# A DLRM interaction tower: ids spread two groups ahead, ten tables looked up by one-hot matmuls, transposes distributed

### Which function is being tuned?

```python
e = jnp.stack([tbl_0[ids[:, 0]], ..., tbl_25[ids[:, 25]]], axis=1)      # 512 x 26 x 128, f32
all_vecs = jnp.concatenate([dense[:, None, :], e], axis=1)              # 512 x 27 x 128
interactions = jnp.einsum('bnd,bmd->bnm', all_vecs, all_vecs)
rows, cols = np.triu_indices(27, k=1)
z = jnp.concatenate([dense, interactions[:, rows, cols]], axis=1)
h = jnp.concatenate([z, dense], axis=1)                                 # 512 x 607
h = jnp.maximum(h @ W_top1 + b_top1, 0.0)                               # 607 x 512
h = jnp.maximum(h @ W_top2 + b_top2, 0.0)                               # 512 x 256
y = h @ W_top3                                                          # 256 x 1
```

### Which lines change?

- Field 5 leaves the one-hot lookups and becomes a gathered table, so the last hot group has one table and ten tables are looked up; 16 tables are gathered. The dense vector leaves the first unit for a slot of its own.
- The dense vectors of all four tiles are transposed by four matmuls after the first lookup, and ScalarE moves them with two copies.
- The ids of group p + 2 are spread after the lookup of group p; those of group 1 are spread inside the first filler.
- VectorE takes all four rests of group 1 ahead of its one-hots.
- Units 6 and 7 are transposed before the dot products of tile 0; later units are transposed one by one between the layers instead of several in a row. The second filler is 12 instead of 8.
- The copies of the dot products are signalled in halves, and most come ahead of the first layer's ReLUs.

```diff
--- before.py
+++ after.py
@@ -5,11 +5,12 @@
 P = 128
 SLOTS = 30
 
-HOT_GROUPS = [[1], [0, 9], [12, 16], [17, 19], [22, 25], [4, 5]]
+HOT_GROUPS = [[1], [0, 9], [12, 16], [17, 19], [22, 25], [4]]
 HOT_SLOTS = [29, 20, 10, 22, 24, 26]
 SLOT_COPIES = {29: 0, 20: 1, 10: 28}
-UNITS = [[None, 2, 3, 6], [7, 8, 10, 11], [13, 14, 15, 18], [20, 21, 23, 24]]
+UNITS = [[2, 3, 5, 6], [7, 8, 10, 11], [13, 14, 15, 18], [20, 21, 23, 24]]
 UNIT_SLOTS = [2, 6, 12, 16]
+DENSE_SLOT = 27
 
 QUAD = 32
 CHUNKS = 4
@@ -27,7 +28,8 @@
             at[slot + i] = f + 1
     for fields, slot in zip(UNITS, UNIT_SLOTS):
         for i, f in enumerate(fields):
-            at[slot + i] = 0 if f is None else f + 1
+            at[slot + i] = f + 1
+    at[DENSE_SLOT] = 0
     for slot, copy in SLOT_COPIES.items():
         at[copy] = at[slot]
     return [at[s] for s in range(SLOTS)]
@@ -68,7 +70,7 @@
     NG = len(HOT_GROUPS)
     PC = [tables[g[0]].shape[0] // RP for g in HOT_GROUPS]
     assert all(tables[f].shape[0] == RP * PC[p] for p, g in enumerate(HOT_GROUPS) for f in g)
-    assert len(HOT_GROUPS[0]) == 1 and all(len(g) == 2 for g in HOT_GROUPS[1:])
+    assert len(HOT_GROUPS[0]) == 1 and all(len(g) <= 2 for g in HOT_GROUPS[1:])
     KINDS = sorted(set(PC))
     ROW_AT = {pc: sum(KINDS[:i]) for i, pc in enumerate(KINDS)}
     TABLES_TO = [sum(len(g) for g in HOT_GROUPS[:p + 1]) for p in range(NG)]
@@ -80,10 +82,11 @@
         SLOT_AT.append(SLOT_AT[-1] + (PC[p] // 2 if p == 0 else PC[p]))
         BUILT_TO.append(sum(PC[:p + 1]))
 
+    LEFT, RIGHT = (0, 1), (2, 3)
     NU = len(UNITS)
-    COLD = [f for unit in UNITS for f in unit if f is not None]
+    COLD = [f for unit in UNITS for f in unit]
     assert sorted(COLD + [f for g in HOT_GROUPS for f in g]) == list(range(F))
-    UNITS_AFTER = [[], [0], [1, 2], [3], [4, 5], []]
+    UNITS_AFTER = [[], [0], [1, 2], [3], [4, 5], [6, 7]]
     DVE_UNITS = (9, 11, 13, 15)
 
     def moved_by_dve(s):
@@ -168,7 +171,8 @@
         ids_spread = sem("ids_spread")
         ids_moved = sem("ids_moved")
         still_ready = sem("still_ready")
-        denseT_ready = sem("denseT_ready")
+        dense_transposed = sem("dense_transposed")
+        dense_moved = sem("dense_moved")
         first_in = [sem(f"first_in{h}") for h in range(2)]
         table_in = [sem(f"table_in{j}") for j in range(NT)]
         w1_in = sem("w1_in")
@@ -217,14 +221,14 @@
             a = j % 2 * COLS + first - COL0
             return own[:, a:a + (CHUNKS - 1) * step + 1:step, :]
 
-        def gram_main(copy, t, j):
-            for g in range(4):
+        def gram_main(copy, t, j, quads):
+            for g in quads:
                 last = copy(gram[QUAD * g:QUAD * g + SLOTS, t % 2, :, bass.ts(j, QUAD)],
                             gram_columns(j, SUFFIX_COLUMNS[g], SLOTS))
             return last
 
-        def gram_over(copy, t, j):
-            for g in range(4):
+        def gram_over(copy, t, j, quads):
+            for g in quads:
                 rows = SUFFIX_FROM[g]
                 last = copy(gram[QUAD * g:QUAD * g + rows, t % 2, :, bass.ts(j, QUAD)],
                             gram_columns(j, PREFIX_COLUMNS[g], rows))
@@ -285,11 +289,10 @@
                     if t >= 2:
                         pool.wait_ge(transposed, NU * (t - 2) + k + 1)
                     for f in UNITS[k]:
-                        if f is not None:
-                            nc.gpsimd.indirect_dma_start(
-                                vecs[:, t % 2, COLD.index(f), :], None, tables[f],
-                                bass.IndirectOffsetOnAxis(ap=idx[:, t, f:f + 1].bitcast(mybir.dt.uint32), axis=0),
-                            ).then_inc(gathered[k][t % 2], 16)
+                        nc.gpsimd.indirect_dma_start(
+                            vecs[:, t % 2, COLD.index(f), :], None, tables[f],
+                            bass.IndirectOffsetOnAxis(ap=idx[:, t, f:f + 1].bitcast(mybir.dt.uint32), axis=0),
+                        ).then_inc(gathered[k][t % 2], 16)
 
         @block.tensor
         def _(pe):
@@ -327,7 +330,7 @@
                         pe.wait_ge(hi_ready, 2 * TABLES_TO[p])
                         pe.wait_ge(lo_ready, 2 * TABLES_TO[p])
                     hot = one_hot[:, (SLOT_AT[p] + c) % RING]
-                    for i in range(2):
+                    for i in range(len(HOT_GROUPS[p])):
                         for part in (hi, lo):
                             last = nc.tensor.matmul(ps_big[:, 2 * (p % 2) + i, :], part_of(part, p, i, c),
                                                     hot[:, i, :], start=(c == 0 and part is hi),
@@ -336,21 +339,26 @@
                         last.then_inc(one_hot_used, 1)
                 last.then_inc(group_sums, 1)
 
+            def transpose_dense():
+                pe.wait_ge(dense_in, 16)
+                for t in range(TILES):
+                    last = nc.tensor.matmul(ps_t[1][:, t, :], dense_s[:, t, :], ident[:], start=True, stop=True,
+                                            is_transpose=True)
+                last.then_inc(dense_transposed, 1)
+
             def transpose_unit(s):
                 t, k = divmod(s, NU)
-                n = len([f for f in UNITS[k] if f is not None])
-                pe.wait_ge(gathered[k][t % 2], 16 * n * (t // 2 + 1))
-                if n < 4:
-                    pe.wait_ge(dense_in, 16)
+                pe.wait_ge(gathered[k][t % 2], 16 * len(UNITS[k]) * (t // 2 + 1))
+                if s == 1:
+                    pe.wait_ge(dense_moved, 1)
                 if s >= 2:
                     if s - 2 in DVE_UNITS:
                         pe.wait_ge(xT_dve, moved_by_dve(s - 1))
                     else:
                         pe.wait_ge(xT_act, moved_by_act(s - 1))
                 for i, f in enumerate(UNITS[k]):
-                    src = dense_s[:, t, :] if f is None else vecs[:, t % 2, COLD.index(f), :]
-                    last = nc.tensor.matmul(ps_t[s % 2][:, i, :], src, ident[:], start=True, stop=True,
-                                            is_transpose=True)
+                    last = nc.tensor.matmul(ps_t[s % 2][:, i, :], vecs[:, t % 2, COLD.index(f), :], ident[:],
+                                            start=True, stop=True, is_transpose=True)
                 last.then_inc(transposed, 1)
 
             def dot_products(t):
@@ -381,7 +389,7 @@
                     pe.wait_ge(w1_in, 48)
                 pe.wait_ge(gram_dve, t + 1)
                 pe.wait_ge(gram_act, t + 1)
-                pe.wait_ge(denseT_ready, t + 1)
+                pe.wait_ge(dense_moved, 1)
                 dense_x = denseT[:, t, :]
                 for o in range(OC1):
                     if o >= 2:
@@ -422,32 +430,36 @@
             pe.wait_ge(ident_ready, 1)
             pe.wait_ge(still_ready, 1)
             spread_ids(0)
-            stay_warm(ps_t[1], 8)
+            stay_warm(ps_t[1], 3)
+            spread_ids(1)
+            stay_warm(ps_t[1], 5)
             look_up_first()
-            spread_ids(1)
+            spread_ids(2)
+            transpose_dense()
             for p in range(1, NG):
                 look_up(p)
-                if p + 1 < NG:
-                    spread_ids(p + 1)
+                if p + 2 < NG:
+                    spread_ids(p + 2)
                 for s in UNITS_AFTER[p]:
                     transpose_unit(s)
             dot_products(0)
-            transpose_unit(6)
-            transpose_unit(7)
             transpose_unit(8)
-            stay_warm(ps_m[0], 8)
+            transpose_unit(9)
+            stay_warm(ps_m[0], 12)
             dot_products(1)
             layer1(0)
+            transpose_unit(10)
             layer2(0)
-            for s in range(9, 12):
-                transpose_unit(s)
+            transpose_unit(11)
             layer3(0)
             dot_products(2)
             layer1(1)
+            transpose_unit(12)
             layer2(1)
-            for s in range(12, 16):
-                transpose_unit(s)
+            transpose_unit(13)
             layer3(1)
+            transpose_unit(14)
+            transpose_unit(15)
             dot_products(3)
             layer1(2)
             layer2(2)
@@ -475,7 +487,8 @@
                         dve.wait_ge(group_sums, full)
                     else:
                         wait(dve, one_hot_used, used - full)
-                    dst, src = one_hot[:, n % RING], ids_b[:, p % 2]
+                    two = len(HOT_GROUPS[p])
+                    dst, src = one_hot[:, n % RING, 0:two], ids_b[:, p % 2, 0:two]
                 nc.vector.tensor_scalar(dst, src, row, None, ALU.is_equal).then_inc(one_hot_ready, 1)
 
             def take_lo(p, i, half):
@@ -490,13 +503,13 @@
                 dve.wait_ge(transposed, s + 1)
                 move_unit(copy, s).then_inc(xT_dve, 1)
 
-            def take_main(t, j):
+            def take_main(t, j, quads):
                 dve.wait_ge(dots, t + 1)
```

(123 more changed lines are left out.)

### What does the profiler show before the change?

One profiled execution on the slowest core, in us unless ns is written; L12 is line 12 of the kernel. 1 busy time (PEld: TensorE's weight loads), 2 busy tenths in 40 slices (PEclk: granted clock), 3 DMA queues, 4 the chain that ended last, 5 costly groups with the idle time before them and its releaser, 6 DMA issues.

```text
span 164.4 us, 2586 instructions
## 1 busy us (share of the span) xinstructions
PE 120.1 (73%) x1047; PEld 101.3 (62%) x1047; DVE 75.8 (46%) x165; ACT 56.2 (34%) x136; POOL 64.0 (39%) x68
## 2 busy tenths in 40 slices
PE   2991399319951995099808998549995997699794
PEld 1970278117821783088506787449994996599592
DVE  3845930494039501970099520640177059227311
ACT  3407000740067004900394002680077038325510
POOL 4887777777776720064175600476000000000000
PEclk9999659965997589858995799987999999999999
DMA  4999999929822110001011100011000000000000
GB/s 131 239 247 268 268 256 243 220 58 333 261 65 57 41 34 0 0 16 48 2 32 36 48 0 0 20 48 48 20 0 4 4 0 0 0 4 4 0 0 0
DMA packets 6267, 12.55 MB, mean 76 GB/s; under 512 B 2760, under 2 KB 3272, under 8 KB 6128
## 3 DMA queue, kind: packets, MB, share of 16 engines
q1 hardware_dynamic: 4160, 8.12, 19.0%
q0 software_dynamic: 1920, 3.94, 9.4%
q10 hardware_dynamic: 176, 0.34, 0.7%
HBM read 12.39 MB, written 0.00 MB: 75 GB/s over the span
## 4 chain that ended last, share of the span: by engine, by line
PE 65%; ACT 15%; DVE 14%; issue 3%; DMA 1%; ACTq 0%
PE ps_big L332 31%; PE ps_big L372 10%; PE ps_m L393 8%; DVE one_hot L479 5%; DVE lo L486 5%; ACT table_mem L229 4%; PE ps_big L315 3%; PE ps_t L352 3%; ACT hi L600 3%; PE ps_m L391 3%; PE ps_m L303 2%; PE ps_t L420 2%; PE ps_m L420 2%; ACT table_mem L222 2%; ACT ids_b L622 2%
## 5 line engine op out<-in xcount | busy, mean ns | idle before, releaser
L289 POOL DMA_INDIRECT vecs<-in_tbl,idx x60 | 63.2, 1053 | 49.6 <-PE ps_t L352 32.5
L479 DVE TENSOR_SCALAR one_hot<-ids_b,row_no 125x1024 fp32r<-125x1024 f32 (+1 forms) x52 | 34.6, 695 | 43.8 <-ACT ids_b L622 40.8
L332 PE MATMUL ps_big<-one_hot,hi 125*128 125x512 f32 x84 | 40.5, 482 | 13.0 <-DVE lo L486 13.0
L332 PE MATMUL ps_big<-one_hot,lo 125*128 125x512 f32 x84 | 39.1, 465 | 0.0
L332 PEld LDWEIGHTS ps_big<-one_hot,hi 125*128 125x128 f32 x84 | 20.2, 241 | 18.8 <-DVE one_hot L479 6.8
L352 PE MATMUL ps_t<-ident,vecs 128*128 128x128 f32 x60 | 10.1, 306 | 19.3 <-ACT xT L212 17.9
L622 ACT COPY ids_b<-ps_m 125x512 f32<-125x512 f32 x11 | 6.0, 589 | 53.6 <-PE ps_m L303 53.6
L332 PEld LDWEIGHTS ps_big<-one_hot,lo 125*128 125x128 f32 x84 | 20.0, 238 | 4.6
L352 PEld LDWEIGHTS ps_t<-ident,vecs 128*128 128x128 f32 x60 | 7.5, 156 | 21.0 <-issue 20.9
L393 PE MATMUL ps_m<-table_mem 128*128 128x128 f32 x128 | 16.9, 275 | 0.0
L372 PEld LDWEIGHTS ps_big<-xT 128*64 128x64 f32 x512 | 15.3, 138 | 2.3 <-issue 1.2
(11 more groups left out here) (43 smaller groups left out, 84.0 us busy)
## 6 DMA issues: line engine op xcount, KB each, us to landing
table_mem<-in_tbl SPq DMA_DIRECT2D x8, 448.0 KB
table_mem<-in_tbl SPq DMA_DIRECT2D x2, 560.0 KB
table_mem<-in_w_pairs SPq DMA_DIRECT2D x1, 1024.0 KB, 7.4
vecs<-in_tbl,idx POOLq DMA_INDIRECT x60, 3.2
table_mem<-in_W_top SPq DMA_DIRECT2D x2, 256.0 KB, 4.1
table_mem<-in_W_top SPq DMA_DIRECT2D x1, 512.0 KB, 7.1
table_mem<-in_tbl SPq DMA_DIRECT2D x8, 52.0 KB
table_mem<-in_tbl SPq DMA_DIRECT2D x1, 280.0 KB
```

What stands on the lines that cost most here:

```text
L289: nc.gpsimd.indirect_dma_start(vecs[:, t % 2, COLD.index(f), :], None, tables[f], bass.IndirectOffsetOnAxis(ap=idx[:, t, f:f + 1].bitcast( ...
L332: last = nc.tensor.matmul(ps_big[:, 2 * (p % 2) + i, :], part_of(part, p, i, c), hot[:, i, :], start=(c == 0 and part is hi), stop=(c == P ...
L479: nc.vector.tensor_scalar(dst, src, row, None, ALU.is_equal).then_inc(one_hot_ready, 1)
```

### How fast was the old version?

| | |
|---|---|
| median of three runs | 167.15 us (165.96 to 167.63) |
| profiled execution: its time, its span | 166.16 us, 164.4 us |
| TensorE matmuls busy | 120.1 us (73%) |
| TensorE weight loads busy (overlapping) | 101.3 us |
| VectorE busy | 75.8 us (46%) |
| ScalarE busy | 56.2 us (34%) |
| GpSimd busy | 64.0 us (39%) |
| mean granted TensorE clock | 0.885 of full |
| one-hot lookups' share of the chain that ended last (L332) | 31% |
| starts of the five lookups L332 | 19.30, 36.23, 53.74, 70.64, 87.84 us |
| id spreads ahead of them start | 12.23, 29.15, 46.12, 63.24, 80.23 us |
| starts of the four tiles' dot products | 99.90, 113.10, 127.17, 142.67 us |

### What did the forecast say?

TensorE's lookups set the time up to the first dot products, with VectorE then nearly binding. Savings 27 + 10 + 7 - 3 + 6 = 47 us take the span from 164.4 to 117.4; timed 119.5 us, 8 in 10 between 112 and 129.

### Faster or slower?

Run time went down by 30.6%.

The changed kernel takes 116.1 us (median of four runs, 115.53 to 116.57), the kernel before 167.39 us on the same chip: a ratio of 0.694, 95% interval 0.689 to 0.700. The span of the profiled execution fell from 164.4 to 114.3 us, the mean granted TensorE clock rose from 0.885 to 0.985, and TensorE's matmuls are busy for 92% of the span instead of 73%.

A forecast was written before the change was run, and what follows sets the result against it.

The forecast's parts named there:

- The gaps go: Between TensorE's lookups: five gaps cost 33 us; transposes, spreads and dense step keep some 6 us, so about 27 us goes.
- The lookups run at the higher clock: TensorE's lookups of 32 matmuls: 9.89 us falls to 7.3 us without gaps, four times 2.5, so 10 us less.
- The smaller last group: Last lookup group: falls from 11.52 us to 20 matmuls, 4.6 us, so 7 us less, with lighter VectorE work.
- 3 us given back for bubbles: During the lookups: 3 us added back to the time because VectorE then nearly binds.
- the worry that it nearly binds: VectorE during lookups: builds and rests take 8.7 us a group, as much as TensorE's 7.3 plus transposes and spread.
- The tail: After the lookups: second dot products 3 us sooner, reordered evictions and spread transposes some 3 us more, 6 us in all.
- that four more gathers cost nothing: GpSimd: four more gathers use its idle time; the sum has no term for them.
- the 3 us said: In the tail: second dot products come 3 us sooner, as the unit the filler matmuls waited for is transposed earlier.
- The way to a slower kernel: Lookups before their tables land and transposes behind late gathers restore the gaps, plus filler and gathers: 169 us; slower, chance 0.02.

### Why was the prediction right, and where its steps missed?

The main cause of the 51 us is the spread of the ids two groups ahead. With that part alone the kernel before took 125.57 us instead of 166.85; with that part alone taken back the changed kernel took 147.78 us instead of 116.1. The forecast of 119.5 us (112 to 129) named this cause and held the time; the span fell by 50.1 us where the sum said 47. Its steps:

- **The gaps go (said 27 us, measured 30.8).** In the kernel before, ScalarE's list puts the move of the ids of group p + 2 ahead of the rounding of that group's table, of the copy of group p's sums and of the copies of the units (four gathered vectors, transposed together). The ids came only after the lookup of group p + 1, so all of it stood behind the lookup that it could have run beside, and VectorE's one-hot builds and rests of the table behind it again. From the end of each lookup to the start of the next it took 7.07, 7.08, 7.62, 7.40 and 7.61 us, 36.8 in all; after, 1.23, 1.22, 1.66, 1.00 and 0.9 us, 6.0 in all. The step was 4 us small because it counted the idle time without the spreads (33 us) and then took spreads and transposes off once more.
- **The lookups run at the higher clock (said 10 us, measured 9.7).** Four lookups of 9.84, 9.89, 9.49 and 9.58 us became 7.30, 7.31, 7.26 and 7.26; the granted clock in them rose from about 0.75 to 1.00. That the gap ahead is the cause is shown: with filler matmuls in three gaps of the kernel before, nothing else changed, the three lookups behind them took 7.50 to 7.54 us at a clock of 1.00, the two others, behind gaps left open, stayed slower at 0.87 and 0.85 (8.37 and 10.88 us), and the kernel took 157.65 us instead of 167.07. The Trainium skill, "TensorE: Matmul & The Clock Gate", section "Part 1: The HAM clock gate (the "warmup" mystery)", says that the gate is set by how busy TensorE has been; the traces agree, 0.75 behind some 6 us of idle and 1.00 behind none.
- **The smaller last group (said 7 us, measured 6.9).** 11.52 us became 4.60 us. About 2.4 us of it is clock and not table: with the spread alone two ahead the group of two tables took 9.11 us.
- **3 us given back for bubbles (measured none).** VectorE was busy for all of the 7.31 us of the lookup that starts at 15.77 us and for 7.05 us of the next one's 7.31, so the worry that it nearly binds was right; but it works up to seven one-hots ahead, and no lookup waited for it.
- **Not in the sum: a later first lookup.** The spread of group 1's ids inside the filler and a first lookup of 5.50 instead of 4.78 us ended that phase at 14.54 instead of 12.23 us, 2.3 us later. In that lookup the first ten matmuls took 3.4 us instead of 2.4 us; why was not taken apart.
- **The tail (said 6 us, measured 5.0), and the step that failed: that four more gathers cost nothing, since they use idle GpSimd.** GpSimd was idle for 32.5 us in the kernel before only because TensorE freed its buffers late. With the lookups 45 us shorter it issues without a pause, one gather in 1.25 us, and the second unit of tile 2 came 2.24 us late. The wait also left TensorE idle just ahead of the filler, whose 24 matmuls then took 4.30 instead of 2.84 us (the granted clock from 61.8 to 66.7 us was 0.65). That slower filler is not in every execution: two of the four had a mean granted clock of 1.00 and took 115.53 and 116.13 us. So the second dot products started 11.7 us after the first (before: 13.1), 1.5 us sooner and not 3. With four gathers left out they started 9.0 us after the first, and the changed kernel took 113.15 us: late gathers cost 3.0 us. That stretch was then 4.1 us shorter than in the kernel before, more than the 3 us said; the late gathers took most of it back. With the eleventh table looked up again and 60 gathers it took 117.63 us: the step to ten tables is worth some 1.5 us net.
- **The way to a slower kernel (169 us).** No lookup waited for a table, and no transpose between the lookups waited for a gather; TensorE's only waits for transfers were 2.24 and 0.30 us in the tail. The 169 us were not added up from rows.

The parts make up the whole: 30.8 + 9.7 + 6.9 - 2.3 + 5.0 = 50.1 us of span. That the sum said 47 is in part a balance of misses: the gaps and the bubbles gave 6.8 us more than said, the later first lookup and the tail 3.3 us less. How the 5.0 us of the tail divide between the copies in halves, the transposes one by one and the earlier units 6 and 7 was not taken apart by a run.

### What carries over to other kernels?

When an engine's list has the input of a later stage first (here a small id move) and bulk work of the present stage behind it, ask when that input can be issued; moving three calls to spread ids turned 37 us of gaps into 6. A gap on TensorE costs twice, by its length and by the lower clock of the matmuls behind it: here mostly 2 to 2.6 us for each gap of some 7 us, and 0.9 us behind one of them. An engine's idle time is spare only at the old pace: when the bottleneck shrinks, work out when each late consumer will need its data, and do it again for the new schedule, as the gathers here show.

### What did the runs show of the hardware?

- The same matmul of zeros with 128 columns in f32 takes about 0.12 us from start to start at the higher clock (24 in 2.84 us) and about 0.22 us at a granted clock of 0.51 (16 in 3.42 us, the second filler of the kernel before). At the start of the kernel they take the slower pace too (16 in 3.56 us), although the record shows a granted clock of 1.00 there, so at the start the pace tells more than that record. A filler sized from one stretch covers half as much time in another; the run with 12 filler calls in the gaps missed by this.
- A large share of the chain of waits is no price. The changed kernel's page gives the gathers 26% of the span, since the chain passes back through the transposes of the last unit, which waited 0.30 us for them; TensorE was busy beside nearly all of it, and gathers 5 us earlier brought 3.0 us.
- A lookup matmul of 512 columns, with its weight load beside it, starts 0.2275 us after the one ahead at the higher clock (32 in 7.3 us). The Trainium skill's "TensorE: Matmul & The Clock Gate", section "Wait — 56ns, not 53.3ns?", has 215.7 ns for 512 columns; the measured 227.5 ns is what the times of this kernel follow, and where the 12 ns come from no run here shows.
